# A decoder layer on eight cores: group statistics taken in two pairs, and the output projection begun earlier

## The chip, the cores and the metric

The kernel runs on the eight cores of one Trainium2 chip. Each core computes half (128 tokens) of one of four batch rows, without talking to the others. The metric is the device time of the slowest core, in microseconds (us); a median of several runs is given. Beside the runs there is one profiled execution, from which the trace is. A core has five engines with a queue each: TensorE (PE; its weight loads are shown as PEld), VectorE (DVE), ScalarE (ACT), GpSimd (POOL) and SyncE (SP), which issues most DMA transfers. An engine works through its queue in order; semaphores tie the engines together.

## What is computed

One layer in float32: differential attention with a norm over groups and an output projection, a step with one of four experts chosen per token, and a mixture of experts. The change touches the end of the attention:

```python
s1 = einsum('bhtd,bhsd->bhts', q1, k1) * scale + mask
s2 = einsum('bhtd,bhsd->bhts', q2, k2) * scale + mask
a1, a2 = softmax(s1), softmax(s2)
out = einsum('bhts,bhsd->bhtd', a1 - lam * a2, v)     # 16 heads of 32 values
mean = mean(out, axis=(1, 3))                         # over all tokens and a head's channels
var = var(out, axis=(1, 3))
out = (out - mean) * rsqrt(var + EPS)
out = out * gn_w + gn_b
x = x + out.reshape(B, T, 512) * (1.0 - LAMBDA_INIT) @ Wo
```

`out` is transposed before the mean is taken, so that the axes (1, 3) are the 256 tokens and the 32 values of one head. What follows (`_layernorm` of `x`, the expert step, the second norm, the mixture) is unchanged.

## The kernel before

The 16 heads come in four groups of four (`NG = 4`), since four heads share their keys and values. With 4 x 32 = 128 values a group fills the partitions. Every engine has its program written out by hand; no scheduler orders it. The attention is a loop over the groups, in which the maxima of the scores of group g + 1, the exponentials of group g and the sums and values of group g - 1 are interleaved. All matmul results lie in the eight banks of PSUM (`bank`).

For a group g, in the order of the work:

- `scores(g, i)` on TensorE and `maxima(g, i)` on VectorE give the shift of the softmax; `shifted` brings it into the transposed queries (L1146 on TensorE, L570 on ScalarE).
- `scores_t(g, i, l)` on TensorE (L1188, for the last group with a mask product at L1186) makes the shifted scores, transposed, and `exps` on ScalarE (L581) their exponentials `probs`. GpSimd's `past` (L448) zeroes the masked ones, except for the last group.
- `summed(g, s)` on TensorE (L1217 and L1220) makes the softmax denominators and `valued(g, s)` (L1197 and L1200) the values.
- `invert(g)` on VectorE transposes the denominators (`sums_t`, L833), inverts them (L835) and spreads them (`inv_t`, L837); `normalise(g)` multiplies the values by them (`parts_n`, L846); the halves are added to `ao` (on GpSimd for groups 0 and 1, on VectorE, L851, for 2 and 3).
- `group_stats` and `group_aggr` on VectorE (L860, L865) give a mean and variance of each partition's row, `gmv`.
- `own_tokens(g)` on GpSimd (L433, L436) picks the core's own half of the tokens into `own`. For the last group ScalarE (L635, `own_part`) and VectorE (L958) do it.

Then come the statistics of heads, which need sums across the 32 partitions of a head. `group_mean(k, gs)` on TensorE multiplies `gmv` by the matrices `centre` (L1243, the distance of each row's mean from its head's mean) and `blk` (L1245, head averages); `group_means(k, gs)` on VectorE copies the distances (L874) and squares them (L876), with a single instruction (L872) where `gs` holds one group; `group_var(k, gs)` on TensorE adds the averages of the squares (L1250); `group_vars(k, gs)` on VectorE adds EPS (L880) and copies the mean (L882); GpSimd takes the power -0.5 (L487); `centred(g)` on VectorE (L886) subtracts the mean and multiplies by `gn_w`; last, `y` of a group is made on ScalarE (L642), for group 3 on VectorE (L966), and TensorE multiplies it by `Wo` (L1332) into the bank that holds the core's own rows `x_own` (L1326). From that `norm(0)` on VectorE makes `xc` (L974), and with it the next stage begins. `k` numbers the two halves in which this is done, `HALVES`: groups 0 to 2, and group 3.

A matmul of float32 operands is issued as two TensorE instructions, so the trace shows two for each one written. `warm(bank, n)` issues n filler products (L1097) that nobody reads; they keep TensorE running. `low(i)` on GpSimd and `high_piece(i)` on ScalarE split expert weights for the mixture (L307 and L587), in gaps of the attention.

Of the kernel before, what the change touches and what calls it, by code (L numbers as in the profile page):

```python
# [22 lines left out]
ALU = mybir.AluOpType  # L23
# [4 lines left out]
P = 128  # L28
# [37 lines left out]
def build(nc, a, out):  # L66
    ctx = ExitStack()
    with ctx:
# [240 lines left out]

        HALVES = (slice(0, NG - 1), slice(NG - 1, NG))  # L310

# [30 lines left out]
        def _(pool):  # L342
# [95 lines left out]
            def low(i):  # L438
                pool.wait_ge(w_hi, i + 1)
                low_piece(pool, i).then_inc(w_lo, 1)  # L440

            def past(g, i):

                first, s, t = BLOCKS[i]
                for l in range(2):
                    pool.wait_ge(*taken(ring_use(g, first + l)))
                    block = prob(g, s, t, l)
                    pool.affine_select(block, block, [[0, REP], [1, P]], ALU.is_ge, 0.0, base=0, channel_multiplier=-1  # L448
                                       ).then_inc(a_kept, 1)
# [10 lines left out]
            for g in range(NG):  # L460
# [12 lines left out]
                if g + 1 < NG:  # L473
                    shift(g + 1, 1)
                    past(g, 2)
                if g > 0:
                    own_tokens(g - 1)
                if g > 1:
                    low(g + 1)
                if g == 0:  # L480
# [3 lines left out]
                                       ).then_inc(b_bias, 1)  # L484
            for k, gs in enumerate(HALVES):
                pool.wait_ge(g_eps, k + 1)
                pool.tensor_tensor(gtmp[:, 3, gs], gtmp[:, 2, gs], minus_half.to_broadcast([P, gs.stop - gs.start]),  # L487
                                   ALU.pow).then_inc(g_var, 1)
            pool.wait_ge(g_y_last, 1)
# [28 lines left out]
        def _(act):  # L518
# [104 lines left out]
            def row_means(rows, at, n, sums):  # L623
# [8 lines left out]
            high_piece(6)  # L632

            act.wait_ge(a_ao_last, NG - ON_POOL)
            act.activation(own_part[:, NG - 1, 0, :], ao[:, NG - 1, 0:P], ACT.Copy, scale=const[:, C_OWN0:C_OWN0 + 1]  # L635
                           ).then_inc(g_half, 1)


            for g in range(NG - 1):
                act.wait_ge(g_var, 1)  # L640
                act.wait_ge(g_cen, g + 1)
                act.activation(y[:, g, :], own[:, g, :], ACT.Identity, scale=gtmp[:, 3, g:g + 1],  # L642
                               bias=gn[:, 1, g:g + 1]).then_inc(g_y, 1)

# [69 lines left out]
        def _(dve):  # L714
# [152 lines left out]
            def group_means(k, gs):  # L867

                dve.wait_ge(g_off, k + 1)
                dev = bank[:, DEV_BANK[k], gs]  # L870
                if gs.stop - gs.start == 1:
                    dve.tensor_scalar(gtmp[:, 1, gs], dev, dev, None, ALU.mult).then_inc(g_dev, 1)  # L872
                    return
                mark(dve.tensor_copy(gtmp[:, 1, gs], dev))  # L874
# [39 lines left out]
            for g in range(NG):  # L914
# [7 lines left out]
                if g == NG - 1:  # L922
                    row_sums(s_own, x_own[:, :].unsqueeze(1), 0, 1)
                    row_sums(s_wo, wo, 1, 2)
                    row_sums(s_wo, wo, 3, 2, 2)
                if g > 0:
                    invert(g - 1)
                    normalise(g - 1)
                    if g - 1 >= ON_POOL:
# [6 lines left out]
                if g > 0:  # L936
# [5 lines left out]
            invert(last)  # L942
            group_means(0, HALVES[0])
            normalise(last)
            group_vars(0, HALVES[0])
            add_halves(last)
            group_stats(last)
            group_aggr(last)

            settle()  # L950
            dve.wait_ge(gn_ready, 2)
            dve.wait_ge(g_own, last)
            centred(0)
            centred(1)
            group_means(1, HALVES[1])
            centred(2)
            dve.wait_ge(g_half, 1)
            mark(dve.scalar_tensor_tensor(own[:, last, :], ao[:, last, P:], const[:, C_OWN1:C_OWN1 + 1],  # L958
                                          own_part[:, last, 0, :], ALU.mult, ALU.add))
            group_vars(1, HALVES[1])  # L960
            settle()
            centred(last)

# [129 lines left out]
        def _(pe):  # L1093
# [213 lines left out]
            for l in range(2):  # L1307
                scores_t(NG - 1, 0, l)
            shifted(NG - 1, 1)
            summed(NG - 2, 1)  # L1310
            valued(NG - 2, 0)
            for l in range(2):
                scores_t(NG - 1, 1, l)
# [3 lines left out]
            outputs(NG - 1)  # L1317
            pe.wait_ge(gn_ready, 2)
            group_mean(0, HALVES[0])
            warm(WARM_BANK, 2)  # L1320
            group_var(0, HALVES[0])

            warm(WARM_BANK, 7)
            group_mean(1, HALVES[1])
            pe.wait_ge(w_mean, 1)
            pe.matmul(bank[:, WO_BANK, 0:D + 1], ident[:, :], x_own[:, :], start=True, stop=False, skip_group_check=True)  # L1326
            warm(WARM_BANK, 1)
            group_var(1, HALVES[1])
            pe.wait_ge(w_mean, 2)
            for g in range(NG):  # L1330
                pe.wait_ge(*(g_y, g + 1) if g < NG - 1 else (g_y_last, 1))
                last = pe.matmul(bank[:, WO_BANK, 0:D + 1], y[:, g, :], wo[:, g, :], start=False, stop=g == NG - 1,  # L1332
                                 skip_group_check=True)
            last.then_inc(g_wo, 1)

# [213 lines left out]
```

## Time and profile before

| | us |
|---|---|
| median of 3 runs | 95.16 (95.14 to 95.18) |
| the profiled execution | 95.0 |
| its span, first to last instruction of the slowest core | 93.3 |
| spans of the eight cores | 92.5 to 93.3 |
| TensorE busy, share of the span | 83.9, 90% |
| VectorE busy | 68.3, 73% |
| GpSimd busy | 59.7, 64% |
| ScalarE busy | 48.2, 52% |
| share of TensorE, VectorE, DMA, ScalarE and GpSimd in the chain that ended last | 72%, 9%, 7%, 6%, 1% |

Times in the trace are counted from the start of the span. A busy share is a mean over stages; the chain of waits follows the work back from the last instruction, at each step to what released it, and is read in order of time. A timeline row merges like instructions and shows the first start, the time from there to the end of the last, and in brackets how long the engine was idle before, and for whom. The durations of neighbouring matmuls overlap, so for TensorE the distance between starts counts. The weights have all been transferred by about 31 us; the stretch of the change lies between 46 and 61 us.

### The profile page before, as it was taken

The page shows a single profiled execution, that of the slowest core. Times are in us where ns is not written, and L with a number is a line of the kernel's source. Part 1 is how long each engine was busy: PE and PEld are TensorE (multiplying, and loading weights), DVE is VectorE, ACT ScalarE, POOL GpSimd, SP SyncE. Part 2 cuts the span into 40 slices and gives each one's busy share as a digit, 9 for nine tenths or more (in the row PEclk, how much of TensorE's full clock was granted, in tenths as well). Part 3 has the DMA queues.
Part 4 walks back from the last instruction along what each step waited for, and adds up shares of the span by engine and source line. Part 5 has one row for each costly group of instructions (what it writes and reads, how often), then busy time and mean ns, then how long its engine had stood idle before and what let it go on. Part 6 is the DMA issues. An engine that isn't in the chain of part 4 may idle for free.

```text
span 93.3 us, 1753 instructions; the slowest of 8 cores (92.5 to 93.3 us)
## 1 busy us (share of the span) xinstructions
PE 83.9 (90%) x606; PEld 60.5 (65%) x606; DVE 68.3 (73%) x175; ACT 48.2 (52%) x99; POOL 59.7 (64%) x97
## 2 busy tenths in 40 slices
PE   3947899699779999999999999989899999999980
PEld 1427588477439557945464455749685769999960
DVE  5952896999988689969976999687734487755610
ACT  0530388124996889593866905442490752552400
POOL 5990695313999998799596474458993799800000
PEclk9999999999999999999999999999999999999999
DMA  1978999999997000000000000000000000000001
GB/s 26 199 227 267 318 345 299 329 345 311 332 346 238 5 0 0 7 0 0 4 0 7 0 0 0 0 0 7 0 0 0 0 0 4 0 7 0 0 0 56
DMA packets 5393, 8.58 MB, mean 92 GB/s; under 512 B 548, under 2 KB 4229, under 8 KB 5384
## 3 DMA queue, kind: packets, MB, share of 16 engines
q1 hardware_dynamic: 4808, 8.06, 27.2%
q10 hardware_dynamic: 576, 0.41, 2.4%
q8 instruction: 5, 0.08, 0.4%
q14 instruction: 4, 0.03, 0.1%
HBM read 8.33 MB, written 0.13 MB: 91 GB/s over the span
## 4 chain that ended last, share of the span: by engine, by line
PE 72%; DVE 9%; DMA 7%; ACT 6%; issue 1%; POOL 1%; ACTq 0%; DVEq 0%
PE bank L1146 8%; DMA w_pairs<-dram_w_pairs 7%; PE bank L1188 6%; PE bank L1390 6%; PE bank L1391 5%; PE bank L1173 4%; PE bank L1217 4%; PE bank L1342 4%; PE bank L1351 4%; PE bank L1119 3%; PE bank L1170 3%; PE bank L1197 3%; PE bank L1396 3%; PE bank L1097 3%; PE bank L1332 2%; PE bank L1220 2%
## 5 line engine op out<-in xcount | busy, mean ns | idle before, releaser
L827 DVE TENSOR_REDUCE nmax<-bank 128x2 f32<-128x512 f32 (+1 forms) x24 | 15.2, 680 | 1.5 <-PE bank L1173 1.5
L581 ACT ACTIVATE probs<-bank 128x512 f32<-128x512 f32 x24 | 13.0, 593 | 6.2 <-PE bank L1188 6.2
L307 POOL TENSOR_TENSOR gu_lo<-gu,gu_hi 128x704 fp32r<-128x704 f32 x8 | 13.4, 1685 | 0.5 <-DVE y L966 0.5
L1173 PE MATMUL bank<-kt,qt 128*128 128x256 f32 (+1 forms) x32 | 11.6, 425 | 0.0
L1188 PE MATMUL bank<-qt,kt 128*128 128x512 f32 x24 | 10.1, 457 | 1.0 <-ACT probs L581 0.5
L1146 PEld LDWEIGHTS bank<-ident_r,stack_q 128*128 128x128 f32 x64 | 8.5, 190 | 2.0 <-issue 0.6
L1097 PE MATMUL bank<-filler 128*128 128x512 bf16 x26 | 8.4, 447 | 1.5 <-DVE filler L731 1.5
L1146 PE MATMUL bank<-ident_r,stack_q 128*128 128x128 f32 x64 | 9.1, 275 | 0.3 <-DVE stack_q L780 0.2
L1170 PE MATMUL bank<-mask,ident_b 128*128 128x256 bf16 (+1 forms) x24 | 7.6, 317 | 0.7 <-DVE qt L816 0.7
L1119 PE MATMUL bank<-w_pairs,xt 128*128 128x256 f32 x24 | 6.3, 391 | 1.7 <-DMA w_pairs<-dram_w_pairs 1.7
L448 POOL TENSOR_SCALAR_AFFINE_SELECT probs<-probs 128x512 f32<-128x512 f32 x12 | 7.4, 639 | 0.0
L685 ACT ACTIVATE gate_t<-bank,half_b 128x176 f32<-128x176 f32 (+1 forms) x9 | 3.8, 425 | 6.0 <-PE bank L1396 5.8
L420 POOL TENSOR_SCALAR stack_q<-nmax 128x8 fp32r<-128x8 f32 x8 | 1.9, 243 | 7.5 <-DVE nmax L827 7.5
L307 POOL TENSOR_TENSOR dn_lo<-dn,dn_hi 128x1024 fp32r<-128x1024 f32 (+1 forms) x3 | 6.5, 2205 | 0.0
L1173 PEld LDWEIGHTS bank<-kt,qt 128*128 128x128 f32 x32 | 6.3, 197 | 0.3
L587 ACT ACTIVATE gu_hi<-gu 128x704 fp32r<-128x704 f32 x8 | 6.2, 789 | 0.0
L1188 PEld LDWEIGHTS bank<-qt,kt 128*128 128x128 f32 x24 | 4.3, 191 | 2.5 <-ACT probs L581 0.8
L1119 PEld LDWEIGHTS bank<-w_pairs,xt 128*128 128x128 f32 x24 | 4.2, 190 | 2.5 <-DMA w_pairs<-dram_w_pairs 2.1
L570 ACT ACTIVATE qt<-bank 128x512 fp32r<-128x512 f32 x8 | 4.8, 604 | 1.6 <-PE bank L1146 1.6
L1097 PEld LDWEIGHTS bank<-filler 128*128 128x128 bf16 x26 | 2.8, 117 | 4.4 <-issue 2.0
L1390 PE MATMUL bank<-gu_hi,xnt 128*128 128x352 f32 x16 | 5.6, 347 | 0.0
L1027 DVE SCALAR_TENSOR_TENSOR gate_a<-gate_t,bank 128x176 f32<-128x176 f32 (+1 forms) x9 | 3.2, 356 | 3.0 <-ACT gate_t L685 2.9
(196 smaller groups left out, 218.3 us busy)
## 6 DMA issues: line engine op xcount, KB each, us to landing
gu<-dram_gu SPq DMA_DIRECT2D x4, 704.0 KB, 14.3
dn<-dram_dn SPq DMA_DIRECT2D x1, 1664.0 KB, 19.4
ct<-dram_ctx SPq DMA_DIRECT2D x1, 1024.0 KB, 11.7
sgu<-dram_sgu SPq DMA_DIRECT2D x1, 712.0 KB, 10.6
w_pairs<-dram_w_pairs SPq DMA_DIRECT2D x2, 256.0 KB, 6.3
wo<-dram_wo SPq DMA_DIRECT2D x1, 512.0 KB, 9.4
xt<-dram_xt SPq DMA_DIRECT2D x1, 256.0 KB, 3.3
w_pairs<-dram_w_pairs ACTq DMA_DIRECT2D x1, 256.0 KB, 6.2
```

What stands on the lines that cost most here:

```text
L307: return engine.tensor_tensor(lo, w, hi.bitcast(F32), ALU.subtract)
L448: pool.affine_select(block, block, [[0, REP], [1, P]], ALU.is_ge, 0.0, base=0, channel_multiplier=-1).then_inc(a_kept, 1)
L581: act.activation(prob(g, s, t, l), ring_bank(k).rearrange("p (h s) -> p h s", h=REP), ACT.Exp, scale=DH ** -0.5).then_inc(a_taken, 1)
L587: act.activation(hi, w, ACT.Copy).then_inc(w_hi, 1)
L827: dve.tensor_reduce(out, score_bank(g, i).rearrange("p (m s) -> p m s", m=n), AX_X, ALU.max, negate=True).then_inc(a_max, 1)
L1097: pe.matmul(bank[:, b, :], filler[:, 0:P], filler[:, :], start=True, stop=True)
L1119: last = pe.matmul(dst, xt[:, c, t * P:(t + 1) * P], w_pairs[:, k, c, :], start=c == 0, stop=c == ND - 1)
L1146: last = pe.matmul(ring_bank(k)[:, h * P:(h + 1) * P], stack_q[:, t, REP * g + h, :, :, :].rearrange("p l v d -> p (l v d)"), ident_r[:, : ...
L1170: pe.matmul(diagonal, ident_b[:, :], mask[:, :].unsqueeze(1).to_broadcast([P, 2 * len(heads), P]), start=True, stop=False, skip_group_chec ...
L1173: last = pe.matmul(o[:, j, :, :], qt[:, REP * g + h, t * P:(t + 1) * P], kt[:, :, g, 0:n], start=False, stop=True, skip_group_check=True)
L1188: pe.matmul(o, kt[:, l, g, s * P:(s + 1) * P], qt[:, REP * g:REP * (g + 1), t * P:(t + 1) * P], start=not masked, stop=True, skip_group_ch ...
L1390: pe.matmul(o, lhs, rhs[0], start=start, stop=False, skip_group_check=True)
```

## The change

`HALVES` becomes groups 0 and 1, and groups 2 and 3. The statistics of the first pair are taken inside the last turn of the loop; those of the second pair at the end.

- TensorE: `group_mean(0, ...)` stands behind the last `shifted` and ahead of `summed(2, 1)`, with a wait for the last maxima, since it writes to banks of the scores; `group_var(0, ...)` stands behind `valued(2, 0)`. Behind the last values come the product of the own rows and the Wo products of groups 0 and 1, then four fillers, the mean of the second pair, one filler, its variance, four fillers and the Wo products of groups 2 and 3.
- VectorE: `group_means(0, ...)` goes ahead of `invert(2)`, and `group_vars(0, ...)`, `centred(0)` and `centred(1)` behind it. After the last group the own tokens are combined, then come `group_means(1, ...)`, `group_vars(1, ...)`, `centred(2)`, `centred(3)`.
- GpSimd: the fourth and fifth low piece are both done in the third turn of the loop; the power of the first pair is taken ahead of `own_tokens(2)`.
- ScalarE: `y` of groups 0 and 1 goes ahead of `own_part`, `y` of group 2 stays behind it, and now waits for the second power.

```diff
-        HALVES = (slice(0, NG - 1), slice(NG - 1, NG))
+        HALVES = (slice(0, NG // 2), slice(NG // 2, NG))
...
+            def deviations(k):
+
+                gs = HALVES[k]
+                pool.wait_ge(g_eps, k + 1)
+                pool.tensor_tensor(gtmp[:, 3, gs], gtmp[:, 2, gs], minus_half.to_broadcast([P, gs.stop - gs.start]),
+                                   ALU.pow).then_inc(g_var, 1)
...
+                if g == NG - 1:
+                    deviations(0)
                 if g > 0:
                     own_tokens(g - 1)
-                if g > 1:
-                    low(g + 1)
+                if g == NG - 2:
+                    low(3)
+                    low(4)
...
+            scaled(0)
+            scaled(1)
             act.wait_ge(a_ao_last, NG - ON_POOL)
             act.activation(own_part[:, NG - 1, 0, :], ao[:, NG - 1, 0:P], ACT.Copy, scale=const[:, C_OWN0:C_OWN0 + 1]
                            ).then_inc(g_half, 1)
...
+            scaled(2)
...
+                if g == NG - 1:
+                    group_means(0, HALVES[0])
                 if g > 0:
                     invert(g - 1)
+                    if g == NG - 1:
+                        group_vars(0, HALVES[0])
+                        settle()
+                        dve.wait_ge(gn_ready, 2)
+                        dve.wait_ge(g_own, 2)
+                        centred(0)
+                        centred(1)
                     normalise(g - 1)
...
             shifted(NG - 1, 1)
+            pe.wait_ge(gn_ready, 2)
+            pe.wait_ge(a_max, S_USES * NG)
+            group_mean(0, HALVES[0])
             summed(NG - 2, 1)
             valued(NG - 2, 0)
+            group_var(0, HALVES[0])
...
             outputs(NG - 1)
...
             pe.wait_ge(w_mean, 1)
             pe.matmul(bank[:, WO_BANK, 0:D + 1], ident[:, :], x_own[:, :], start=True, stop=False, skip_group_check=True)
+            pe.wait_ge(w_mean, 2)
+            projected(0)
+            projected(1)
+            warm(WARM_BANK, 4)
+            group_mean(1, HALVES[1])
             warm(WARM_BANK, 1)
             group_var(1, HALVES[1])
...
+            warm(WARM_BANK, 4)
+            projected(2)
+            projected(NG - 1).then_inc(g_wo, 1)
```

On TensorE, in the last group's scores, this stood in a row before (L1146 the last shifted queries, L1220 and L1197 the second sums and first values of group 2, L1188 scores of group 3):

```order
L1146 MATMUL bank<-ident_r,stack_q 128x128 x4
L1220 MATMUL bank<-probs,ones 32x2x128 x4
L1197 MATMUL bank<-probs,v 32x256 x4
L1197 MATMUL bank<-probs,v_second 32x256 x4
L1188 MATMUL bank<-qt,kt 128x512 x2
```

and now, with the lines counted in the changed kernel:

```order
L1155 MATMUL bank<-ident_r,stack_q 128x128 x4
L1252 MATMUL bank<-gmv,centre 128x2
L1254 MATMUL bank<-gmv,blk 128x4
L1229 MATMUL bank<-probs,ones 32x2x128 x4
L1206 MATMUL bank<-probs,v 32x256 x4
L1206 MATMUL bank<-probs,v_second 32x256 x4
L1259 MATMUL bank<-gtmp,blk 128x2
L1197 MATMUL bank<-qt,kt 128x512 x2
```

Three matmuls written, so six instructions of the trace, have come between. On TensorE behind the last values stood:

```order
L1200 MATMUL bank<-probs,v_second 32x128 x4
L1243 MATMUL bank<-gmv,centre 128x3
L1245 MATMUL bank<-gmv,blk 128x6
L1097 MATMUL bank<-filler 128x512 x2
L1250 MATMUL bank<-gtmp,blk 128x3
L1097 MATMUL bank<-filler 128x512 x7
L1243 MATMUL bank<-gmv,centre 128x1
L1245 MATMUL bank<-gmv,blk 128x2
L1326 MATMUL bank<-x_own,ident 128x257
L1097 MATMUL bank<-filler 128x512
L1250 MATMUL bank<-gtmp,blk 128x1
L1332 MATMUL bank<-wo,y 128x257 x4
```

and now:

```order
L1209 MATMUL bank<-probs,v_second 32x128 x4
L1338 MATMUL bank<-x_own,ident 128x257
L1334 MATMUL bank<-wo,y 128x257 x2
L1106 MATMUL bank<-filler 128x512 x4
L1252 MATMUL bank<-gmv,centre 128x2
L1254 MATMUL bank<-gmv,blk 128x4
L1106 MATMUL bank<-filler 128x512
L1259 MATMUL bank<-gtmp,blk 128x2
L1106 MATMUL bank<-filler 128x512 x4
L1334 MATMUL bank<-wo,y 128x257 x2
```

Two of the four Wo products are ahead of the last mean, two behind the last variance. On VectorE, from the last group's inverse on, stood:

```order
L837 STREAM_TRANSPOSE inv_t<-bank 128x512
L874 COPY gtmp<-bank 128x3
L876 TENSOR_TENSOR gtmp<-gtmp 128x3
L846 TENSOR_TENSOR parts_n<-bank,inv_t 128x512
L880 TENSOR_SCALAR gtmp<-bank 128x3
L882 COPY gtmp<-bank 128x3
L851 TENSOR_TENSOR ao<-parts_n 128x256
L860 BN_STATS gstat<-ao 128x6
L728 CAST passed<-filler 128x1
L865 BN_AGGR gmv<-gstat 128x2
L886 TENSOR_SCALAR own<-own,gtmp,gn 128x128 x2
L872 TENSOR_SCALAR gtmp<-bank 128x1
```

and now:

```order
L847 STREAM_TRANSPOSE inv_t<-bank 128x512
L856 TENSOR_TENSOR parts_n<-bank,inv_t 128x512
L861 TENSOR_TENSOR ao<-parts_n 128x256
L870 BN_STATS gstat<-ao 128x6
L738 CAST passed<-filler 128x1
L875 BN_AGGR gmv<-gstat 128x2
L964 SCALAR_TENSOR_TENSOR own<-ao,const,own_part 128x128
L881 COPY gtmp<-bank 128x2
L883 TENSOR_TENSOR gtmp<-gtmp 128x2
```

Nothing stands between the inverse and `parts_n` any more, and the last copy and square are of two columns, behind the combination of the own tokens.

## Rows read from the trace of the kernel before

**Rows 1.** The page: the span, and TensorE's granted clock in 40 slices.

```profile
span 93.3 us, 1753 instructions; the slowest of 8 cores (92.5 to 93.3 us)
...
PEclk9999999999999999999999999999999999999999
```

**Rows 2.** The chain that ended last, 44 to 62 us: start, us, what.

```profile
47.92 0.57 PE bank L1220 x8
...
49.35 0.67 PE bank L1188 x2
...
53.11 0.73 DVE sums_t L833
...
58.70 2.05 PE bank L1332 x8
```

**Rows 3.** Timeline of VectorE: start, us, line, out<-in, count [idle before <-releaser].

```profile
46.70 1.27 DVE L855 TENSOR_REDUCE row_sum<-wo 128x2 f32<-128x512 f32 x2
...
51.18 0.69 DVE L846 TENSOR_TENSOR parts_n<-bank,inv_t 128x512 f32<-128x512 f32 x1 [0.86 <-PE bank L1200]
...
54.16 0.72 DVE L837 STREAM_TRANSPOSE inv_t<-bank 128x512 f32<-128x512 f32 x1
54.80 0.12 DVE L874 COPY gtmp<-bank 128x3 f32<-128x3 f32 x1
54.96 0.41 DVE L876 TENSOR_TENSOR gtmp<-gtmp 128x3 f32<-128x3 f32 x1
55.29 0.68 DVE L846 TENSOR_TENSOR parts_n<-bank,inv_t 128x512 f32<-128x512 f32 x1
...
57.64 0.22 DVE L872 TENSOR_SCALAR gtmp<-bank 128x1 f32<-128x1 f32 x1
...
59.64 0.35 DVE L966 TENSOR_SCALAR y<-own,gtmp,gn 128x128 f32<-128x128 f32 x1 [0.29 <-POOL gtmp L487]
...
60.78 0.49 DVE L974 TENSOR_SCALAR xc<-bank 128x256 f32<-128x256 f32 x1 [0.20 <-PE bank L1332]
```

**Rows 4.** Timeline of TensorE, the last two rows from narrow windows.

```profile
54.27 0.38 PE L1243 MATMUL bank<-gmv,centre 128*128 128x3 f32 x2
...
54.74 0.59 PE L1097 MATMUL bank<-filler 128*128 128x512 bf16 x2
55.42 0.39 PE L1250 MATMUL bank<-gtmp,blk 128*128 128x3 f32 x2
55.66 1.67 PE L1097 MATMUL bank<-filler 128*128 128x512 bf16 x7
57.22 0.38 PE L1243 MATMUL bank<-gmv,centre 128*128 128x1 f32 x2
...
58.42 0.28 PE L1250 MATMUL bank<-gtmp,blk 128*128 128x1 f32 x2
...
59.08 0.82 PE L1332 MATMUL bank<-wo,y 128*128 128x257 f32 x3
...
59.52 0.60 PE L1332 MATMUL bank<-wo,y 128*128 128x257 f32 x2
```

**Rows 5.** Other engines: waits, POOL and ACT timelines, and single lines (ns min/median/max).

```profile
PEld bank L1220 <- ACT probs L581: 0.6, 1, 0.6
...
48.89 1.69 POOL L307 TENSOR_TENSOR gu_lo<-gu,gu_hi 128x704 fp32r<-128x704 f32 x1
52.41 0.76 POOL L433 TENSOR_TENSOR own_part<-ao,const 128x128 f32<-128x128 f32 x2 [1.84 <-DVE ao L851]
...
L487 POOL TENSOR_TENSOR gtmp<-gtmp,const x2: 553/809/1065, 56.1 to 59.0; 128x3 f32<-128x3 f32 x1, 128x1 f32<-128x1 f32 x1
...
L374 POOL TENSOR_TENSOR rstd_a<-var_a,const x1: 733/733/733, 10.1 to 10.1; 128x2 f32<-128x2 f32 x1
...
56.46 0.40 ACT L635 ACTIVATE own_part<-ao,const 128x128 f32<-128x128 f32 x1 [2.67 <-DVE ao L851]
...
L642 ACT ACTIVATE y<-own,gn,gtmp x3: 477/479/492, 57.5 to 58.3; 128x128 f32<-128x128 f32 x3
```

More of the change, by code:

```diff
@@ L484, in _ @@
                                        ).then_inc(b_bias, 1)
[L485 to L488, printed above, removed]
+            deviations(1)
             pool.wait_ge(g_y_last, 1)
@@ L632, in _, with scaled @@
             high_piece(6)
+            def scaled(g):
+                act.wait_ge(g_var, 1 + g // (NG // 2))
+                act.wait_ge(g_cen, g + 1)
+                act.activation(y[:, g, :], own[:, g, :], ACT.Identity, scale=gtmp[:, 3, g:g + 1],
+                               bias=gn[:, 1, g:g + 1]).then_inc(g_y, 1)
+            scaled(0)
+            scaled(1)
             act.wait_ge(a_ao_last, NG - ON_POOL)
@@ L636, in _ @@
                            ).then_inc(g_half, 1)
[L639 to L643, printed above, removed]
+            scaled(2)
             def residual(k, b):
@@ L870, in group_means @@
                 dev = bank[:, DEV_BANK[k], gs]
-                if gs.stop - gs.start == 1:
-                    dve.tensor_scalar(gtmp[:, 1, gs], dev, dev, None, ALU.mult).then_inc(g_dev, 1)
-                    return
                 mark(dve.tensor_copy(gtmp[:, 1, gs], dev))
@@ L942, in _ @@
             invert(last)
-            group_means(0, HALVES[0])
             normalise(last)
-            group_vars(0, HALVES[0])
             add_halves(last)
@@ L948, in _ @@
             group_aggr(last)
[L950 to L956, printed above, removed]
             dve.wait_ge(g_half, 1)
@@ L959, in _ @@
                                           own_part[:, last, 0, :], ALU.mult, ALU.add))
+            group_means(1, HALVES[1])
             group_vars(1, HALVES[1])
             settle()
+            dve.wait_ge(g_own, last)
+            centred(2)
             centred(last)
@@ L1317, in _, with projected @@
             outputs(NG - 1)
[L1318 to L1324, printed above, removed]
+            def projected(g):
+                pe.wait_ge(*(g_y, g + 1) if g < NG - 1 else (g_y_last, 1))
+                return pe.matmul(bank[:, WO_BANK, 0:D + 1], y[:, g, :], wo[:, g, :], start=False, stop=g == NG - 1,
+                                 skip_group_check=True)
             pe.wait_ge(w_mean, 1)
             pe.matmul(bank[:, WO_BANK, 0:D + 1], ident[:, :], x_own[:, :], start=True, stop=False, skip_group_check=True)
+            pe.wait_ge(w_mean, 2)
[3 more added lines that the diff above has]
+            group_mean(1, HALVES[1])
             warm(WARM_BANK, 1)
             group_var(1, HALVES[1])
[L1329 to L1334, printed above, removed]
+            warm(WARM_BANK, 4)
+            projected(2)
+            projected(NG - 1).then_inc(g_wo, 1)
             def gates(h, cs, es=range(E1)):
```

## The prediction

> **What bounds the kernel now.** I read the page first, for the span and the clock: the profiled core spans 93.3 us, and TensorE was granted its full clock in all 40 slices [rows 1]. Then the chain of waits around the change. It runs on TensorE through the whole scores stretch: the second sums of group 2 start there at 47.92 us, and only at 53.11 us does it pass to VectorE, with the transposed sums of the last group; it comes back to TensorE with the products by `blk` and the Wo products, which it follows in one run of 2.05 us (eight instructions, two for each of the four products) up to the `xc` of the next stage at 60.78 us [rows 2]. So two stretches matter. In the first, 47.9 to 54.3 us, TensorE sets the time, and whatever is put into its queue there should push all that follows. In the second, 54.3 to 60.8 us, it is a relay: VectorE, TensorE, GpSimd, VectorE, TensorE, with filler products on TensorE that cost nothing. Then the timelines of VectorE [rows 3] and of TensorE [rows 4] give the hand-overs, and the rows of the other engines say where there is room [rows 5]. After 61 us the order of the work is unchanged, so I look only for how late `xc` is.
>
> **First move: six narrow products into the scores.** The mean of groups 0 and 1 (two products, four TensorE instructions) goes ahead of the second sums of group 2, their variance (one product, two instructions) ahead of the last scores. In the trace before, the four instructions of a mean take from 54.27 to 54.74 us, 0.47 us, and the two of a variance from 55.42 to 55.66 us, 0.24 us [rows 4]. They are paced by their start to start, hardly by their few columns, and two columns in place of three should change nothing. In the old place fillers and VectorE's work covered them. In the new one the chain runs on TensorE, so I count all of it: **+0.71 us** on the last group's sums and everything behind. The bounds are 0, if TensorE has holes there, and 0.75 us. For a hole speaks the weight load of the second sums, which sat idle 0.6 us for ScalarE's probabilities [rows 5]; against it, that the chain stays on TensorE [rows 2] and that ScalarE in turn gets those probabilities from TensorE, so that its release slides too. I take the upper end.
>
> A rule of the Trainium skill speaks for the other end. The row first: a product with three columns takes about 0.12 us from its start to the next instruction's (0.47 us for four) [rows 4]. The page "TensorE: Matmul & The Clock Gate", section "Step-by-step: what each phase is for", says that weight loads are pulled ahead of running products, so that these would hide behind the scores; and "Wait — 56ns, not 53.3ns?" puts the floor of start to start near 25 ns, which makes an estimate of 0.15 us for all six. By that the whole sum below would be 0.36 us in place of 0.92. The trace agrees with it only in that loads do run beside products; its spacing is nearly five times that floor, so I go by the rows.
>
> Does TensorE have to wait in the new places? The mean needs the aggregate of group 1, ready before the row sums begin at 46.70 us [rows 3]. The squares for the variance come from VectorE, which is free of its row sums at 47.97 us; with the mean's two products at 47.9 us, its copy can start near 48.3 us and the squares reach TensorE 0.62 us later, the distance from 54.80 to 55.42 us [rows 3, 4], near 49.0 us. TensorE asks for them after the first values of group 2, at about 49.3 + 0.4 = 49.7 us (where the last scores began before, and the mean's half microsecond) [rows 2]. Cover: 0.7 us. On VectorE the copy and the squares end before the sums of group 2 come; the four operations behind its inverse (two small, two centrings of some 0.3 us) lie in the 0.86 us in which it waits for the values before `parts_n` at 51.18 us [rows 3]. At no cost, then, and about 0.1 us if that gap were gone. GpSimd does its two low pieces back to back from 48.89 us, so until 52.3 us, then the first power of two columns (0.73 us) until 53.1; `own_tokens(2)` before started at 52.41 us for an `ao` that now comes 0.71 later, at 53.1 us [rows 5]. Nothing there is late. No DMA is moved.
>
> **Second move: the last normalisation is freed.** The inverse of the last group ends at 54.16 + 0.72 = 54.88 us, but `parts_n` starts only at 55.29, since copy and square of the first three groups stand between them. With 0.03 us for the hand-over it could start at 54.91 us: **-0.38 us** [rows 3]. The two small operations behind `parts_n` are gone too, but they lay in its shadow, and I count nothing for them. The last mean on TensorE so starts 0.71 - 0.38 = 0.33 us later than before, at 57.55 us. The own rows and the first two Wo products now have to be out of the way: from 54.98 us some 0.5 us for the rows, 0.9 us for the two products and 0.85 us for four fillers end near 57.2 us, with 0.3 us to spare. Their `y` on ScalarE take 0.48 us each and lie in its idle 2.67 us before `own_part` [rows 5].
>
> **Third move: the last relay.** Before, from the last mean (57.22 us) to the last variance product (58.42 us) lay 1.20 us [rows 4], in which the own rows and a filler stood in front of the variance. Now the filler alone stands there, but VectorE needs two operations in place of one: 0.42 us until its first (57.22 to 57.64 us), 0.16 us to the square (54.80 to 54.96 us) and 0.46 us from there to TensorE (54.96 to 55.42 us) make 1.04 us [rows 3, 4]: **-0.16 us**. The power is over two columns in place of one: 0.73 us against 0.55 [rows 5], **+0.18 us** (the bounds: 0 and +0.51, the three columns at 1.06 us that `y0` to `y2` had). Behind it, `y` of group 3 took VectorE 0.35 us before, and now `y` of group 2 takes ScalarE 0.48 us [rows 3, 5], **+0.13 us**, and group 3's is ready in that time. Last, TensorE has two Wo products behind the power in place of one. A product's two instructions lie 0.44 us apart (59.08 to 59.52 us) [rows 4]: **+0.44 us** (0.51 by the whole run of 2.05 us over four). That two products have gone from the tail gives nothing by itself: they were done in the time in which the power and `y` of group 3 were made, and only the last product, in the 0.8 us from the end of the last `y` at 59.99 us to `xc`, lay behind them [rows 3].
>
> **The sum.** 0.71 - 0.38 - 0.16 + 0.18 + 0.13 + 0.44 = **+0.92 us** at `xc`, and from there to the end, since the work behind it is in unchanged order and its chain names no GpSimd and no DMA wait. The profiled execution took 95.0 us (span 93.3 us and 1.7 us around it) and the median of the runs is 95.16 us, 0.16 above; I expect a profiled span of 94.2 us, an execution of 95.9 us, and a median of 95.16 + 0.92 = 96.08, say 96.05 us.
>
> **Rivals.**
> A, hidden products (15%): the six products find room in the scores, wholly or in most part. Then the first term is 0 to 0.25 us and the sum +0.21 to +0.46, a time of 95.4 to 95.6 us. The wait of the weight load speaks for it, the chain against it. The Trainium skill's rule above is this rival.
> B, a new wait in front of the scores (10%): the squares come later than the 49.7 us at which TensorE asks for them. It decides from a delay of 0.7 us on VectorE; the last scores, ScalarE's exponentials and the last sums would then stand behind it. At a delay of 1.0 us, 0.3 us are lost and the time is 96.35 us. A power of 1.06 us would add as much.
> C, not slower (10%): narrow operations are nearly free. The six products hide (0), the square of two columns takes VectorE no longer than the single operation of 0.22 us at 57.64 us (-0.19 us against 0.41) [rows 3], and the second column of the power costs nothing: 0 - 0.38 - 0.16 - 0.19 + 0 + 0.13 + 0.44 = -0.16 us, 95.0 us. Those three can give back 0.71 + 0.19 + 0.18 = 1.08 us together; it decides from 0.92 us of that. The spacing of the narrow products and the power's growth with each column speak against it, the small cost of `tensor_copy`, 0.16 us to the next operation, for it [rows 3 to 5].
> That the clock drops in the new pause of TensorE before the third Wo product, about 0.8 us, I give nothing: the clock was whole in every slice [rows 1], the first ones, with TensorE's longest waits, among them.
>
> **How the numbers follow.** 65% for the forecast, with its own range of 95.85 to 96.3 us: the product at 0.51 us, the six at 0.55 to 0.75 us, the power a tenth either way. 15% for A, 10% for B, 10% for C. The range that leaves out C and the far end of B is 95.4 to 96.35 us. A measurement of this kernel can tell about 0.2% (0.19 us) from no change. Slower by more: forecast, A and B, 90% less the low edge of A, 87%; within 0.2%: 8%; faster: 5%.
>
> **What would show it.** In the trace of the changed kernel: the last group's transposed sums at 53.8 us in place of 53.11 (0.71 us) for the first move, at 53.1 to 53.3 if A holds; `parts_n` right behind `inv_t`, at 55.6 us; the last mean at 57.5 us, 1.04 us to its variance product; a power of 0.73 us; TensorE idle or on fillers until near 60.5 us, then four Wo instructions; `xc` at 61.7 us. If the fillers or the first two Wo products still run at 57.55 us, my cover of 0.3 us was wrong and the mean is late by that. If `xc` is late by another amount than the end, something behind it has moved too.

## The result and the profile after

| | before | after |
|---|---|---|
| median, 10 runs each | 95.15 us (95.03 to 95.93) | 97.41 us (96.77 to 97.69) |
| ratio of the times | | 1.022 (95% interval 1.019 to 1.025) |
| profiled execution, its span | 95.0, 93.3 | 97.03, 95.3 |
| spans of the cores | 92.5 to 93.3 | 93.7 to 95.3 |
| granted clock, lowest core | 1.00 | 0.979 |

The change costs 2.26 us, where +0.9 was forecast with a range up to 96.35 us. The page of the changed kernel shows the first surprise in the row that answers to [rows 1]:

```profile
span 95.3 us, 1753 instructions; the slowest of 8 cores (93.7 to 95.3 us)
...
PEclk9999999999999999999999999759999999999998
```

TensorE's clock is low in slices 26 and 27. The same per stretch, TensorE of core 1 (us, busy and instructions, granted clock, DMA share, GB/s):

```profile
58.00:60.00 2.00, 1.66 (x9) 1.00 0.00 0
60.00:62.00 2.00, 1.67 (x5) 0.66 0.00 0
62.00:64.00 2.00, 2.00 (x7) 0.50 0.00 0
64.00:66.00 2.00, 1.99 (x16) 0.99 0.04 8
```

For 3.4 us (the last 1.4 us of the stretch 60 to 62 us and the whole of the next) the engine ran at 0.50, the lower of its two levels, 1.2 in place of 2.4 GHz. Core 3 of the same execution kept 1.00 throughout, so it shows the change without the clock. Since the start of a program varies by some tenths between cores, I count the times below from the start of the last shifted queries of group 3, behind which the change begins. It is the first row of each of these timelines of TensorE; before, core 1:

```profile
47.37 0.56 PE L1146 MATMUL bank<-ident_r,stack_q 128*128 128x128 f32 x4
```

after, core 1:

```profile
46.95 0.56 PE L1155 MATMUL bank<-ident_r,stack_q 128*128 128x128 f32 x4
47.34 0.33 PE L1252 MATMUL bank<-gmv,centre 128*128 128x2 f32 x2
47.53 0.36 PE L1254 MATMUL bank<-gmv,blk 128*128 128x4 f32 x2
...
54.13 0.40 PE L1209 MATMUL bank<-probs,v_second 128*32 128x128 f32 x8
...
55.87 1.02 PE L1106 MATMUL bank<-filler 128*128 128x512 bf16 x4
57.56 0.38 PE L1252 MATMUL bank<-gmv,centre 128*128 128x2 f32 x2 [0.67 <-DVE gmv L875]
...
58.39 0.38 PE L1259 MATMUL bank<-gtmp,blk 128*128 128x2 f32 x2
58.63 1.02 PE L1106 MATMUL bank<-filler 128*128 128x512 bf16 x4
60.33 1.81 PE L1334 MATMUL bank<-wo,y 128*128 128x257 f32 x4 [0.68 <-ACT y L645]
```

There are two pauses of TensorE that the kernel before did not have, 0.67 and 0.68 us, and the four last Wo instructions take 1.81 us; on core 3 they take 1.14 (the row from which its times count, and these):

```profile
47.29 0.56 PE L1155 MATMUL bank<-ident_r,stack_q 128*128 128x128 f32 x4
...
60.69 1.14 PE L1334 MATMUL bank<-wo,y 128*128 128x257 f32 x4 [0.68 <-ACT y L645]
```

VectorE of core 1, which answers to [rows 3]:

```profile
49.58 0.72 DVE L847 STREAM_TRANSPOSE inv_t<-bank 128x512 f32<-128x512 f32 x1
...
50.44 1.69 DVE L893 TENSOR_SCALAR own<-own,gtmp,gn 128x128 f32<-128x128 f32 x2
52.06 0.68 DVE L856 TENSOR_TENSOR parts_n<-bank,inv_t 128x512 f32<-128x512 f32 x1
...
55.62 0.69 DVE L856 TENSOR_TENSOR parts_n<-bank,inv_t 128x512 f32<-128x512 f32 x1
...
62.18 0.49 DVE L983 TENSOR_SCALAR xc<-bank 128x256 f32<-128x256 f32 x1 [1.38 <-PE bank L1334]
```

and `xc` of core 3:

```profile
61.86 0.49 DVE L983 TENSOR_SCALAR xc<-bank 128x256 f32<-128x256 f32 x1 [0.71 <-PE bank L1334]
```

The two centrings take 1.69 us where two took 0.57 us before. The view of their line (ns min/median/max):

```profile
L893 DVE TENSOR_SCALAR own<-own,gtmp,gn x4: 336/344/1436, 50.4 to 59.3; 128x128 f32<-128x128 f32 x4
```

The timelines of a narrow window on the first centring, and of GpSimd beside it:

```profile
50.22 0.12 DVE L887 TENSOR_SCALAR gtmp<-bank 128x2 f32<-128x2 f32 x1
50.27 0.14 DVE L889 COPY gtmp<-bank 128x2 f32<-128x2 f32 x1
50.44 1.44 DVE L893 TENSOR_SCALAR own<-own,gtmp,gn 128x128 f32<-128x128 f32 x1
...
50.10 1.70 POOL L307 TENSOR_TENSOR gu_lo<-gu,gu_hi 128x704 fp32r<-128x704 f32 x1
...
59.05 0.70 POOL L446 TENSOR_TENSOR gtmp<-gtmp,const 128x2 f32<-128x2 f32 x1 [4.48 <-DVE gtmp L887]
```

One centring took 1.44 us and ended at 51.88 us, 0.08 us behind GpSimd's fifth low piece, which runs from 50.10 to 51.80 us. That piece stands there because the change has moved it. Not everything on VectorE was held: the two small operations at 50.22 and 50.27 us, which read a bank of PSUM, took 0.12 and 0.14 us beside the same piece. The power in the last relay takes 0.70 us, where 0.73 was forecast.

The same points from all traces, in us behind the last shifted queries (the start of an instruction less the start of that row):

| | before | after | e2, low piece back |
|---|---|---|---|
| last values on TensorE | 6.57 | 7.18 | 7.18 |
| last `parts_n` | 7.92 | 8.67 | 8.15 |
| last mean | 9.85 | 10.61 | 10.09 |
| last variance | 11.05 | 11.44 | 10.92 |
| third Wo product | | 13.38 | 12.86 |
| `xc`, clock 1.00 | 13.41 | 14.57 (core 3) | 14.04 |
| `xc`, clock fallen | | 15.23 (core 1) | |

The last column is a run of the next section. All cores of a kernel at full clock agree in these within 0.05 us, so single traces tell these shifts well, on whatever chip. `xc` is 1.16 us late without the clock and 1.82 us with it. To its end core 1 takes 48.35 us from that row on (95.3 - 46.95), core 3 47.21 (94.5 - 47.29): the clock costs a core 1.14 us in all, 0.66 of it up to `xc` and the rest behind it, where the clock is low until about 64 us.

### The profile page after: what moved, and what is told of

The parts are those of the page before. It is cut to its first block, busy times and chain, and to the rows that moved or that the text cites. A ratio compares the mean times of both kernels' runs of the same rounds, so it can differ in the third digit from the quotient of the medians.

```text
span 95.3 us, 1753 instructions; the slowest of 8 cores (93.7 to 95.3 us)
## 1 busy us (share of the span) xinstructions
PE 86.1 (90%) x605; PEld 61.8 (65%) x605; DVE 69.4 (73%) x176; ACT 48.2 (51%) x99; POOL 59.4 (62%) x97
## 4 chain that ended last, share of the span: by engine, by line
PE 70%; DVE 10%; issue 7%; ACT 6%; POOL 3%; DVEq 0%; POOLq 0%
PE bank L1155 8%; PE bank L1106 7%; PE bank L1404 5%; PE bank L1197 5%; PE bank L1405 5%; PE bank L1182 4%; PE bank L1356 4%; PE bank L1365 4%; PE bank L1226 3%; PE bank L1128 3%; PE bank L1179 3%; PE bank L1410 3%; PE bank L1334 2%; PE bank L1206 2%; ACT probs L588 2%
## 5 line engine op out<-in xcount | busy, mean ns | idle before, releaser
L1197 PE MATMUL bank<-qt,kt 128*128 128x512 f32 x24 | 10.1, 458 | 1.0 <-ACT probs L588 0.5
L1106 PE MATMUL bank<-filler 128*128 128x512 bf16 x25 | 9.3, 498 | 1.5 <-DVE filler L741 1.5
L1197 PEld LDWEIGHTS bank<-qt,kt 128*128 128x128 f32 x24 | 4.4, 191 | 2.2 <-ACT probs L588 0.8
L1405 PE MATMUL bank<-gu_lo,xnt 128*128 128x352 f32 x16 | 5.2, 323 | 0.0
```

Source lines behind the costliest of these rows:

```text
L1106: pe.matmul(bank[:, b, :], filler[:, 0:P], filler[:, :], start=True, stop=True)
L1197: pe.matmul(o, kt[:, l, g, s * P:(s + 1) * P], qt[:, REP * g:REP * (g + 1), t * P:(t + 1) * P], start=not masked, stop=True, skip_group_ch ...
L1405: pe.matmul(o, lhs, rhs[1], start=False, stop=False, skip_group_check=True)
```

## The experiments

The time of this program is that of the slowest of eight cores. On three of the four chips that the runs were given single cores also fell to half clock in the first microseconds, somewhere between 7 and 17 us, behind the wait for the weights, whatever the kernel; this lengthens some times below and is no part of the change, so I compare clocks by core and the points above.

### The two pauses and the clock

`e1_fillers` and, with the changed kernel beside it, again:

```diff
             projected(1)
-            warm(WARM_BANK, 4)
+            warm(WARM_BANK, 7)
             group_mean(1, HALVES[1])
...
-            warm(WARM_BANK, 4)
+            warm(WARM_BANK, 7)
             projected(2)
```

> The changed kernel with seven fillers in place of four in both places at the end, ahead of the last mean and ahead of the third Wo product. In the changed kernel TensorE idles 0.67 and 0.68 us there, and on core 1 the granted clock is 0.66 in the stretch 60 to 62 us and 0.50 in 62 to 64 us, where it was 1.00 before the change. Theory A (the two pauses bring the clock down, and the slowest of eight cores pays): the granted clock is 1.0 on all eight cores, their spans all near 94.4 us, and the time falls by about 1.0 us, from 97.4 to 96.3 or 96.4. Rival B (the lower clock has nothing to do with the pauses and comes from elsewhere on the chip): some cores still show 0.98 and the time stays at 97.4, or rises by the fillers that run late, up to 0.1 us.

> The changed kernel once more, beside the fillers and the combined version on the same chip. In the last call one core in some runs, of the kernel before too, showed its lower clock from 9 to 13 or 16 us, behind the wait for the first weights; that has nothing to do with the change and disturbs the comparison of times. Theory A (the pauses of 0.67 and 0.68 us bring the clock down near 60 us on some cores): among its eight cores some have a granted clock near 0.98, more of them than in the kernel before, and where the profile has such a core, its low stretch lies between 60 and 65 us. Cores at full clock span 94.3 to 94.5 us. Rival B: no core shows a low stretch there; the low clock of the first chip was a matter of that chip.

> The changed kernel with seven fillers in place of four in both places, again. Theory A: no core's clock falls between 60 and 65 us; cores span 94.4 us as in the changed kernel's undisturbed ones, and the time is 0.9 to 1.1 us below the changed kernel's if the chip leaves the first microseconds alone. Rival B: as many cores near 0.98 as in the changed kernel.

The changed kernel again gave 97.42 us (97.28 to 97.45, ratio 1.018, 1.007 to 1.028), and three of its eight profiled cores fell, all at 59 to 65 us. One of them, core 5, in the timeline of TensorE:

```profile
58.14 1.02 PE L1106 MATMUL bank<-filler 128*128 128x512 bf16 x4
59.84 2.08 PE L1334 MATMUL bank<-wo,y 128*128 128x257 f32 x4 [0.68 <-ACT y L645]
```

and per stretch (us, busy, granted clock, DMA share, GB/s):

```profile
58.00:60.00 2.00, 1.32 (x7) 0.90 0.00 0
60.00:62.00 2.00, 2.00 (x5) 0.50 0.00 0
62.00:64.00 2.00, 1.82 (x8) 0.75 0.00 0
```

Of the first of these stretches the last 0.4 us are at half clock already, so on this core the clock fell inside the second pause, before the Wo products began at 59.84 us. `xc` comes at 15.25 to 15.52 us on the three fallen cores.

With the fillers the medians were 99.02 and 98.01 us, but their low stretches lay elsewhere. Core 5 of the second, the slowest (windows):

```profile
8.00:10.00 2.00, 2.00 (x8) 0.61 0.96 271
10.00:12.00 2.00, 2.00 (x8) 0.50 1.02 324
60.00:62.00 2.00, 1.96 (x12) 1.00 0.00 0
62.00:64.00 2.00, 1.97 (x10) 1.00 0.00 0
```

The two executions in which every core was above 0.99 took 96.45 and 96.37 us. Then each pause was filled alone, `e11_first_filled` with the first of the two edits and `e12_second_filled` with the second:

> The changed kernel with seven fillers in place of four ahead of the last mean only; the pause of 0.68 us ahead of the third Wo product stays. So far 4 of 16 profiled cores of the changed kernel fell to half clock at 59 to 65 us, and none of 16 with both pauses filled. Theory A (the second, later pause brings the clock down, being the last before it falls): cores near 0.98 with a low stretch from 60 to 64 us are seen as before. Rival B (it takes both pauses, as the sum of idle time): none falls there, and the time is that of the changed kernel at full clock, 96.4 us.

> The changed kernel with seven fillers in place of four ahead of the third Wo product only; the pause of 0.67 us ahead of the last mean stays. Theory A (the second pause is the one that counts): no low stretch at 59 to 65 us, time 96.4 us where the first microseconds are undisturbed. Rival B (both are needed): the same. Rival C (the first pause alone is enough): low stretches begin as before, or earlier, near 58 us.

They gave 96.22 us (96.17 to 97.28, ratio 1.011, 1.002 to 1.020) and 96.66 us (96.35 to 99.05, 1.012, 1.003 to 1.021). The undisturbed executions were 96.17, 96.21 and 96.24 us and 96.35 and 96.45 us, beside 95.03 to 95.14 us of the kernel before. Cores with a mean clock between 0.97 and 0.99, over all executions of a kernel, are counted here. Only a trace tells where the low stretch lies: the early one, of 3.4 us, gives the same mean clock as the late one (0.982 on core 0 of `e2_low4`, low between 8 and 14 us), so a part of every row is early.

| kernel | pauses | cores near 0.98 | profiled cores that fell at 59 to 65 us |
|---|---|---|---|
| before (three chips) | none | 12 of 216 | 0 of 8 |
| changed, both sets | both | 44 of 136 | 4 of 16 |
| both filled, both sets | none | 4 of 64 | 0 of 16 |
| first filled | second | 1 of 32 | 0 of 8 |
| second filled | first | 1 of 32 | 0 of 8 |
| low piece back (below) | second | 3 of 32 | 0 of 8 |

So the two pauses are the cause, and it takes both for a third of the cores to fall: rival B of the first of these two runs. With one pause 5 of 96 cores are near 0.98, as few as with none. That a single pause never does it is not shown: the traces are few, and the changed kernel was not run beside the single pauses. Each of the 17 executions of the changed kernel had at least one such core among its eight, which is why the median carries the price: 97.4 less 96.2 to 96.45, so 1.0 to 1.2 us.

### The low piece and the centring

`e2_low4` puts one edit of the change back, and `e3_both` adds the fillers ahead of the third Wo product:

```diff
-                if g == NG - 2:
-                    low(3)
-                    low(4)
+                if g > 1:
+                    low(g + 1)
```

> The changed kernel with the fifth low piece of GpSimd back in its old place, behind own_tokens(2). In the changed kernel the first centring on VectorE took 1.44 us, beside that piece, and ended with it; three others took 0.34 us. Theory A (VectorE's centring is held up as long as GpSimd's piece runs, and that is the second thing I missed): both centrings take 0.34 us, parts_n of group 2 starts 0.5 to 0.7 us earlier, limited by the values on TensorE, as do the last group's sums; the pause of TensorE ahead of the last mean shrinks from 0.67 to about 0.1 us. Time down by 0.5 us if the clock still falls in the other pause (96.9 us), by 1.0 to 1.5 us if the one pause left does not bring it down. Rival B (the centring waited for something of its own, as the own tokens of group 1): it still takes 1.4 us and the time is unchanged.

> As the run before, with seven fillers in place of four ahead of the third Wo product, so that neither long pause is left. Theory A: clock 1.0 on all cores, span 93.8 to 93.9 us, time 95.8 us, which is 0.6 to 0.7 above the kernel before: the six products (0.6), the power of two columns (0.18), y on ScalarE (0.13) and the second Wo product (0.44), less what the free normalisation and the shorter way to the variance give. Rival B (a term of the sum for the unthrottled case is off by more): over 96.3 us at full clock.

VectorE and GpSimd of `e2_low4`, core 1:

```profile
50.29 0.60 DVE L892 TENSOR_SCALAR own<-own,gtmp,gn 128x128 f32<-128x128 f32 x2
51.22 0.69 DVE L855 TENSOR_TENSOR parts_n<-bank,inv_t 128x512 f32<-128x512 f32 x1 [0.33 <-issue]
...
50.26 0.72 POOL L446 TENSOR_TENSOR gtmp<-gtmp,const 128x2 f32<-128x2 f32 x1 [0.27 <-DVE gtmp L886]
```

Both centrings take 0.60 us, and VectorE stands idle 0.33 us ahead of `parts_n`, until the values are there, as forecast. `xc` comes at 14.04 us in place of 14.57: the low piece cost 0.53 us. The first pause is gone by itself (the mean follows the fillers at 0.15 us), and no profiled core fell near 60 us. The medians, 98.28 and 96.51 us, came from a chip on which the kernel before took 97.95 us, with a core below 0.97 in each execution; `e2_low4` had no undisturbed execution, so its time says little. Undisturbed executions of `e3_both` took 96.02 and 96.31 us, 0.2 to 0.5 above what theory A gave, the second as much as its rival B asked for. In the trace `xc` is at 14.04 us, +0.63 over before, as theory A has it; where the other tenths of those two executions lie stays open.

Is the kernel before subject to the same? `e8_low_pair` makes GpSimd's order of the change in the kernel before, alone:

> The kernel before with one part of the change alone: GpSimd does the fourth and fifth low piece back to back, so that none runs at 53.7 to 55.3 us. Before, the square of three columns on VectorE took 0.41 us and ended at 55.37 us, with that piece; in the changed kernel the same square of two columns took 0.16 us beside no piece. Theory A (VectorE is held up by GpSimd's piece here too): the square takes 0.16 us, parts_n starts 0.25 us earlier, as do the last mean and xc. Rival B (0.41 us is what three columns cost): nothing changes.

Its VectorE, core 1, to be held against [rows 3], where square and `parts_n` stand at 54.96 and 55.29 us:

```profile
53.93 0.72 DVE L838 STREAM_TRANSPOSE inv_t<-bank 128x512 f32<-128x512 f32 x1
54.57 0.12 DVE L875 COPY gtmp<-bank 128x3 f32<-128x3 f32 x1
54.73 0.16 DVE L877 TENSOR_TENSOR gtmp<-gtmp 128x3 f32<-128x3 f32 x1
54.84 0.69 DVE L847 TENSOR_TENSOR parts_n<-bank,inv_t 128x512 f32<-128x512 f32 x1
```

The square of the same three columns takes 0.16 us in place of 0.41, and `xc` comes 0.19 us earlier (13.22). So a row on which my sum rested was itself such a hold-up. (Its 97.67 us is the slow start of one core; the others span 92.3 to 93.2 us.)

### The price of narrow products in the scores

`e4_doubled` is `e3_both` with six more instructions ahead of the first mean:

```diff
+            pe.wait_ge(g_agg, HALVES[0].stop)
+            for _ in range(2):
+                pe.matmul(bank[:, DEV_BANK[0], HALVES[0]], centre[:, :], gmv[:, HALVES[0], 0], ...)
+            pe.matmul(bank[:, DEV_BANK[0], HALVES[0]], centre[:, :], gmv[:, HALVES[0], 0], ...)
             group_mean(0, HALVES[0])
```

> As the run before, with three more products of gmv by centre (six instructions, results overwritten) ahead of the first mean inside the last group's scores. It prices narrow products put into TensorE's queue there. Theory A (TensorE sets the time in that stretch): what follows comes 0.6 to 0.7 us later and the time is 0.6 to 0.7 us above the run before. Rival B (weight loads hide, narrow products are nearly free): under 0.2 us.

The median was 98.48 us on that same chip, the one undisturbed execution 96.79 beside the 96.02 and 96.31 of `e3_both`. The last values slide from 7.18 to 8.15 us and `xc` from 14.04 to 15.02, 0.98 in place of 0.6 to 0.7. The trace tells two parts apart, here the timelines of TensorE, VectorE and GpSimd on core 0:

```profile
47.16 0.56 PE L1154 MATMUL bank<-ident_r,stack_q 128*128 128x128 f32 x4
47.56 0.55 PE L1322 MATMUL bank<-gmv,centre 128*128 128x2 f32 x4
47.97 0.36 PE L1324 MATMUL bank<-gmv,centre 128*128 128x2 f32 x2
48.20 0.36 PE L1251 MATMUL bank<-gmv,centre 128*128 128x2 f32 x2
...
50.45 0.38 PE L1258 MATMUL bank<-gtmp,blk 128*128 128x2 f32 x2 [0.23 <-DVE gtmp L882]
...
48.79 1.60 DVE L882 TENSOR_TENSOR gtmp<-gtmp 128x2 f32<-128x2 f32 x1
...
48.69 1.69 POOL L307 TENSOR_TENSOR gu_lo<-gu,gu_hi 128x704 fp32r<-128x704 f32 x1
```

The six instructions themselves take 0.64 us (47.56 to 48.20), as theory A said; nothing is hidden. They make VectorE's square late enough to start 0.10 us behind GpSimd's fourth low piece, it then takes 1.60 us, and TensorE waits for it ahead of the scores, which makes up the other 0.34 us: the wait of my rival B, with another cause than I had given it. In the changed kernel the square was done 0.4 us before that piece began.

### Two edits that are faster

The rows of before show two things that the change could have taken without its moves into the scores. `e5_own_rows` moves the product of the own rows alone, `e6_square_act` gives copy and square of the first half to ScalarE, and `e7_combined` is both:

```diff
             group_var(0, HALVES[0])
-            warm(WARM_BANK, 7)
+            pe.wait_ge(w_mean, 1)
+            pe.matmul(bank[:, WO_BANK, 0:D + 1], ident[:, :], x_own[:, :], ...)
+            warm(WARM_BANK, 5)
             group_mean(1, HALVES[1])
-            pe.wait_ge(w_mean, 1)
-            pe.matmul(bank[:, WO_BANK, 0:D + 1], ident[:, :], x_own[:, :], ...)
             warm(WARM_BANK, 1)
             group_var(1, HALVES[1])
...
+            act.wait_ge(g_off, 1)
+            act.activation(gtmp[:, 1, HALVES[0]], bank[:, DEV_BANK[0], HALVES[0]], ACT.Square).then_inc(g_dev, 1)
             act.wait_ge(a_ao_last, NG - ON_POOL)
...
             invert(last)
-            group_means(0, HALVES[0])
             normalise(last)
```

> The kernel before with the first of the two edits alone, the own rows' product behind the first variance. It is also a part of the change done alone. Expected: the last variance product 0.70 us behind the last mean in place of 1.20, xc 0.5 us earlier. If the own rows cost nothing where they stood, nothing changes.

> The kernel before with copy and square of the first half's distances as one Square on ScalarE, the second edit of the combined version alone. parts_n starts right behind inv_t, 0.38 us earlier, and so do the last mean and xc, 0.3 to 0.38 us earlier; with the own rows' 0.40 us this is the whole 0.76 us of the combined version.

> The kernel before with two edits and nothing of the change's moves into the scores: the product of the own rows goes from between the last mean and the last variance to behind the first variance (two fillers less there), and copy and square of the first half's distances, which stand before parts_n on VectorE, become one Square on ScalarE, which is idle. From the trace of before: the way from the last mean to the last variance goes from 1.20 to 0.70 us (0.42 to VectorE's operation, 0.22 for it, 0.05 back), and parts_n starts 0.38 us earlier. Theory A (relay between engines sets the end of the attention): 0.5 + 0.38 = about 0.85 us faster, 94.3 us where before has 95.15, cores spanning 92.4 us in place of 93.2. Rival B (the eight Wo instructions of 2.05 us bound the end): they start 0.85 us earlier only if y of groups 0 to 2 are there; if not, 0.3 to 0.5 us.

`e7_combined` takes 94.51 us (94.29 to 98.56), ratio 0.991 (0.986 to 0.995), so it beats both kernels, the one before by under 1%. Eight of its ten executions had all cores above 0.99: seven took 94.29 to 94.65 us, the eighth 98.56, with one core at 96.8 us for a reason that its clock does not show. Of the kernel before on that chip seven were such, six of 95.15 to 95.25 us and one of 95.60. `xc` comes at 12.65 us in place of 13.41, 0.76 us earlier: 0.40 by the own rows (13.01, single run 94.79 us) and 0.37 by the square (13.04, single run 94.65 us). Its core 1, timelines of ScalarE, VectorE and TensorE:

```profile
54.19 0.17 ACT L635 ACTIVATE gtmp<-bank 128x3 f32<-128x3 f32 x1 [0.89 <-PE bank L1245]
...
53.66 0.72 DVE L840 STREAM_TRANSPOSE inv_t<-bank 128x512 f32<-128x512 f32 x1
54.41 0.69 DVE L849 TENSOR_TENSOR parts_n<-bank,inv_t 128x512 f32<-128x512 f32 x1
...
56.40 0.34 PE L1245 MATMUL bank<-gmv,centre 128*128 128x1 f32 x2
...
57.06 0.38 PE L1252 MATMUL bank<-gtmp,blk 128*128 128x1 f32 x2
57.30 2.18 PE L1334 MATMUL bank<-wo,y 128*128 128x257 f32 x8
```

`parts_n` follows `inv_t` at 0.75 us, and the variance follows the mean at 0.66 us. The two instructions of that variance product take 0.38 us, where they took 0.28 before (58.42 us [rows 4]), so the product is done 0.1 us later behind its start; that is the 0.1 us by which the own rows gave less than the 0.5 expected.

## Why the prediction was wrong, point by point

- **Direction and path were right, the time not.** Slower, by the relay at the end of the attention; `xc` moved by 1.16 us at full clock, where the sum had 0.92, and the other 1.1 us of the median is the clock.
- **The clock: the step that failed most.** "That the clock drops in the new pause of TensorE before the third Wo product, about 0.8 us, I give nothing." I had seen that pause (it measured 0.68 us), but not the other ahead of the last mean, for which I had worked out 0.3 us and called it cover; it became 0.67 us, and the runs that fill one of the two show that both together bring the clock down. The reason I gave, that no slice of before was low, was drawn from one execution, and from a trace in which the fillers stood (on three other sets 27 of 216 cores of the same kernel had a mean clock under 0.99). It should have been a rival with a price of its own.
- **VectorE's cover: the second step that failed.** "The four operations behind its inverse ... lie in the 0.86 us in which it waits ... At no cost, then." I had noted that GpSimd's two low pieces run back to back until 52.3 us, beside those very operations, and asked only whether GpSimd was late, not what its piece does to VectorE. One centring took 1.44 us, 1.1 of it held up, and 0.53 us of that reached `xc`. The Trainium skill's page "SBUF — State Buffer", section "Who interferes with whom", says that VectorE and GpSimd share a pair of SBUF ports: `tensor_scalar` can enter a mode that takes the pair, and whichever issues first then blocks the other for its whole instruction; `tensor_tensor` with both inputs in SBUF contends with a GpSimd instruction that reads SBUF. The traces agree: the centring (1.44 us beside the piece, 0.34 without) and the square (1.60 and 0.41 us beside it, 0.16 without) ended within 0.1 us of the piece each time. Which mode the centring ran in, no run here shows.
- **The six products: +0.71, measured +0.61** (the last values from 6.57 to 7.18 us); six others cost 0.64. Rival A, hidden products, is out: they took 0.10 us each. With it goes what I drew from the floor near 25 ns in the Trainium skill's page "TensorE: Matmul & The Clock Gate", section "Wait — 56ns, not 53.3ns?".
- **The free normalisation: -0.38, measured -0.38** (in `e2_low4` +0.61 at the values and +0.23 at `parts_n`).
- **The shorter way to the variance: -0.16, measured -0.37** (1.20 to 0.83 us). The 0.46 us that I took from the square to TensorE held the 0.25 us of hold-up that `e8_low_pair` shows.
- **The rest of the relay: +0.75, measured +0.76** (variance to `xc` 2.36 before, 3.12 in `e2_low4`). The terms are right to some hundredths (the power 0.70 us against 0.55, `y` on ScalarE 0.49 against 0.35, the second Wo product 0.44), but that the total fits to 0.01 us is luck: the variance product's two instructions take 0.1 us longer than before, which no term had, and the hand-over from the power to `y` is 0.07 us shorter.
- **The sum with these:** 0.61 - 0.38 - 0.37 + 0.76 = 0.62 us, which is `e2_low4`'s 0.63; with 0.53 for the low piece 1.16; with some 1.1 us for the clock on the slowest core the 2.26 measured. Without its two misses the forecast would have stood 0.3 us too high.
- **Rival B** had the right place, a wait for the squares ahead of the scores, but a delay of 0.7 us on VectorE did not come about here; **rival C** is out, as no narrow product was free.

## What to carry to other kernels

Fillers are part of the schedule: a change that makes an engine's queue arrive early at a wait opens a pause, and two short pauses near each other cost more than their sum if the clock falls, on the slowest of all cores in nearly every run. When an instruction of VectorE is moved, ask which instruction of GpSimd runs beside it, and when a GpSimd piece is moved, which small VectorE operations it now covers; a duration taken from a row may hold such a wait already. Look for the single product or copy that stands in front of a relay step and move that one alone: two such edits gave 0.7 us, where the rearrangement lost 2.3.

## What the runs showed that I had not expected

- Two pauses of 0.67 and 0.68 us were followed by half clock for 3.4 us, in all four traces that show it; 44 of 136 cores, one third, were near 0.98. With one of the pauses alone it was 5 of 96, no more than the 12 of 216 of the kernel before. Why one core falls and its neighbour with the same trace does not, these runs leave open.
- The first microseconds can do the same: in the second run with both pauses filled core 5 waited 1.93 us for its weights and ran at half clock from 8 to 16 us. In the profile of the kernel before core 1 waited 1.73 us there and kept the whole clock, but on one chip 8 of 56 cores of that kernel had a mean clock near 0.965. That mean stands, in the traces of the other kernels, for one early low stretch of 6.8 us.
- A VectorE operation on two columns took 1.60 us beside a GpSimd operation of 1.69 us that had started 0.10 us earlier, and 0.16 us without it.
